# A cross-attention and mixture-of-experts layer: the last attention tile's steps reordered, expert picks from shifted logits, first weight splits moved earlier

## The diff under test

- In step 32 TensorE weighs the values of tile 31 to the end before it does the output projection of tile 30 and the logits of tile 29. VectorE divides the sums of tile 31 in the same step.
- The logits of tiles 29 to 31 are written to another PSUM bank (LB instead of PJ).
- The second normalisation of tile 31 is one VectorE instruction, instead of two on GpSimd.
- The picks are made from the logits less the row's maximum, without the softmax's sum and division. The gate of each pick comes from the exponentials: exp(l) / (1 + exp(second)).
- The first expert's first two weight quarters (w1) are split during step 33, the high parts on ScalarE and the low parts on VectorE. Of the other two (w2), the low parts are made after the first rows' low part.

```diff
--- before
+++ after
...
                     pool.wait_ge(sem("var2_made"), t - 1)
                     g.tensor_tensor(rstd2[:, u:u + 1], var2[:, u:u + 1], minus_half[:, 0:1], ALU.pow)\
                         .then_inc(sem("rstd2_made"), 1)
+                if within(t - 2, NT - 1):
...
-                a.activation(score[:, tiles, :], score[:, tiles, :], ACT.Exp).then_inc(sem("router_exp"), 1)
+                a.activation(e_all[:, tiles, :], below[:, tiles, :], ACT.Exp).then_inc(sem("router_exp"), 1)
+
+            def second_exp(part, tiles):
+                act.wait_ge(sem("second_made"), part + 1)
+                a.activation(e_second[:, tiles], second[:, tiles], ACT.Exp).then_inc(sem("router_exp"), 1)
+
+            def split_quarter(e, par, n):
+                wait(act, sem("fc2_done"), SPE * (e - 1))
+                wait(act, load_w1 if n < 2 else load_w2, 16 * (e + 1))
+                hi, lo, raw = w_parts(par, n)
+                a.activation(hi, raw, ACT.Copy).then_inc(sem("w_hi_made"), 1)
...
+                if t == NT + 1:
+                    act.wait_ge(sem("scores_done"), 2 * NT)
+                    for n in range(2):
+                        split_quarter(0, 0, n)
...
-                    a.activation(logits[:, ds(t - 3, 1), :].rearrange("p a e -> p (a e)"), banks[:, PJ, 256:256 + NE],
+                    a.activation(logits[:, ds(t - 3, 1), :].rearrange("p a e -> p (a e)"),
+                                 banks[:, PJ if t < NT else LB, 256:256 + NE],
...
             router_exp(1, LATE)
+            second_exp(0, EARLY)
+            second_exp(1, LATE)
...
-            for n in range(4):
+            for n in range(2, 4):
                 split_quarter(0, 0, n)
...
+                        if bank == LB:
+                            pe.wait_ge(sem("logits_made"), t - 3)
+                        elif within(t - 2, NT):
+                            pe.wait_ge(sem("x2_made"), t - 1)
...
+
+                transpose_probs(2)
+                if t == NT:
+                    weigh_values(1)
+                    transpose_probs(3)
+                    weigh_values(2)
+                    weigh_values(3)
+                    project()
+                    transpose_second()
+                    route(LB)
+                else:
+                    project()
+                    weigh_values(1)
+                    transpose_probs(3)
+                    transpose_second()
+                    weigh_values(2)
+                    route(PJ if t < NT else LB)
+                    weigh_values(3)
...
-            def pick_shift(tiles):
+            def pick_top(tiles):
                 dve.wait_ge(sem("logits_made"), tiles.stop)
-                then(v.tensor_reduce(tsum[:, tiles], logits[:, tiles, :], AX, ALU.max))
-                v.tensor_tensor(score[:, tiles, :], logits[:, tiles, :], over_e(tsum, tiles), ALU.subtract)\
+                then(v.tensor_reduce(top[:, tiles], logits[:, tiles, :], AX, ALU.max))
+
+            def pick_below(part, tiles):
+                v.tensor_tensor(below[:, tiles, :], logits[:, tiles, :], over_e(top, tiles), ALU.subtract)\
                     .then_inc(sem("router_shifted"), 1)
-
...
+                dve.wait_ge(sem("router_shifted"), part + 1)
+
+            def first_ranked(tiles):
+                return first_of[:].unsqueeze(1).to_broadcast([P, tiles.stop - tiles.start, NE])
+
+            def pick_first(tiles):
+                then(v.scalar_tensor_tensor(weigh[:, tiles, :], below[:, tiles, :], 0.0, first_ranked(tiles),
+                                            ALU.is_equal, ALU.mult))
+                then(v.tensor_reduce(tpick[:, 0, tiles], weigh[:, tiles, :], AX, ALU.max))
 
...
             def pick_out(part, tiles):
                 dve.wait_ge(sem("sel_made"), NR * part + 1)
-                then(v.scalar_tensor_tensor(score2[:, tiles, :], sel[:, 0, tiles], -2.0, score2[:, tiles, :],
+                then(v.scalar_tensor_tensor(below_2[:, tiles, :], sel[:, 0, tiles], -BIG, below[:, tiles, :],
                                             ALU.mult, ALU.add))
+
+            def pick_second(part, tiles):
+                v.tensor_reduce(second[:, tiles], below_2[:, tiles, :], AX, ALU.max).then_inc(sem("second_made"), 1)
+                dve.wait_ge(sem("second_made"), part + 1)
+
+            def pick_equal(tiles):
+                then(v.tensor_tensor(weigh[:, tiles, :], below_2[:, tiles, :], over_e(second, tiles), ALU.is_equal))
+
+            def pick_next(tiles):
+                then(v.tensor_tensor(weigh[:, tiles, :], weigh[:, tiles, :], first_ranked(tiles), ALU.mult))
+                then(v.tensor_reduce(tpick[:, 1, tiles], weigh[:, tiles, :], AX, ALU.max))
+
+            def first_weights_lo(n):
+                dve.wait_ge(sem("w_hi_made"), n + 1)
+                hi, lo, raw = w_parts(0, n)
+                v.tensor_tensor(lo, raw, hi.bitcast(f32), ALU.subtract).then_inc(sem("w_lo_made"), 1)
+
+            def sums_done(n):
+                dve.wait_ge(sem("pv_done"), n)
...
             def step(i, u):
                 t = 2 * i + u
...
+                if within(t - 2, NT - 1):
+                    sums_done(t - 1)
                 if t == NT:
-                    pick_sum(0, EARLY)
-                if t == NT + 1:
-                    pick_first(0, EARLY)
+                    pick_first(EARLY)
 
...
                 if t == NT:
-                    pick_share(EARLY)
-                    pick_top(0, EARLY)
-                if t == NT + 1:
                     pick_one(0, EARLY)
                     pick_out(0, EARLY)
-                    pick_top(1, EARLY)
+                    sums_done(NT)
+                if t == NT + 1:
+                    pick_second(0, EARLY)
+                    pick_equal(EARLY)
...
-                    pick_shift(EARLY)
-                if t == NT:
-                    pick_equal(0, EARLY)
+                    pick_top(EARLY)
+                    pick_below(0, EARLY)
                 if t == NT + 1:
-                    pick_equal(1, EARLY)
-                    pick_first(1, EARLY)
+                    pick_next(EARLY)
+                    dve.wait_ge(sem("rstd2_made"), NT)
+                    dve.wait_ge(sem("xn2T_done"), NT - 2)
+                    dve.wait_ge(xn_stored[u], 32 * (PAIRS - 1))
+                    v.tensor_scalar(xn2[:, u, :], xt, mv2[:, u, 0:1], rstd2[:, u:u + 1], ALU.subtract, ALU.mult)\
+                        .then_inc(sem("xn2_made"), 1)
                     pick_one(1, EARLY)
+                    for n in range(2):
+                        first_weights_lo(n)
...
-            pick_shift(LATE)
-            pick_sum(1, LATE)
-            pick_share(LATE)
-            for r in range(NR):
-                pick_top(r, LATE)
-                pick_equal(r, LATE)
-                pick_first(r, LATE)
-                pick_one(r, LATE)
-                if r == 0:
-                    pick_out(1, LATE)
-
-            then(v.tensor_tensor(tsum[:], tmax[:, 0, :], tmax[:, 1, :], ALU.add))
-            then(v.tensor_scalar_max(tsum[:], tsum[:], EPS_GATE))
-            then(v.reciprocal(trec[:], tsum[:]))
-            then(v.tensor_tensor(gates[:], tmax[:], trec[:].unsqueeze(1).to_broadcast([P, NR, NT]), ALU.mult))
+            pick_top(LATE)
+            pick_below(1, LATE)
+            pick_first(LATE)
+            pick_one(0, LATE)
+            pick_out(1, LATE)
+            pick_second(1, LATE)
+            pick_equal(LATE)
+            pick_next(LATE)
+            pick_one(1, LATE)
+
+            dve.wait_ge(sem("sel_made"), 2 * NR)
+            then(v.tensor_tensor(either[:], sel[:, 0], sel[:, 1], ALU.add))
+            dve.wait_ge(sem("router_exp"), 4)
+            then(v.tensor_scalar_add(e_two[:], e_second[:], 1.0))
+            then(v.reciprocal(e_scale[:], e_two[:]))
+            then(v.tensor_tensor(either[:], either[:], e_all[:], ALU.mult))
...
-            v.tensor_tensor(gate_2[:], sel[:, 1], gates[:, 1, :].unsqueeze(2).to_broadcast([P, NT, NE]), ALU.mult)
-            then(v.tensor_tensor(gate_e[:], sel[:, 0], gates[:, 0, :].unsqueeze(2).to_broadcast([P, NT, NE]), ALU.mult))
-            v.tensor_tensor(gate_e[:], gate_e[:], gate_2[:], ALU.add).then_inc(sem("gates_made"), 1)
+            v.tensor_tensor(gate_e[:], either[:], over_e(e_scale, slice(0, NT)), ALU.mult).then_inc(sem("gates_made"), 1)
...
-            for n in range(4):
-                dve.wait_ge(sem("w_hi_made"), n + 1)
-                hi, lo, raw = w_parts(0, n)
-                v.tensor_tensor(lo, raw, hi.bitcast(f32), ALU.subtract).then_inc(sem("w_lo_made"), 1)
...
             dve.wait_ge(sem("ids_made"), 2)
             rows_lo(0, 0)
+            for n in range(2, 4):
+                first_weights_lo(n)
             dve.wait_ge(load_b2, 16)
...
```

More of the change, by code:

```diff
@@ L49, in xattn_moe_kernel @@
     NC = NR * NT
-    EPS_LN, EPS_GATE = 1e-5, 1.1920929e-07
+    EPS_LN = 1e-5
     SCALE = float(DH) ** -0.5
@@ L91, in xattn_moe_kernel @@
```

(54 more changed lines are left out.)

## The computation

```python
x = x + attention(layernorm(x), ctx)             # 16 heads of 16
h = layernorm(x).reshape(N, D)                   # N = 4096, D = 256
scores = softmax(h @ wg)                         # E = 8
gates, idx = top_k(scores, 2)
gates = gates / clip(sum(gates, -1), EPS)        # EPS = 1.19e-07
masks = one_hot(idx, E)
loc = cumsum(masks, 0) - 1 + offsets[None]       # place in the expert's buffer
keep = loc_sel < C                               # C = 1280
buf[idx * C + loc_sel] = h                       # rows that are kept
y = silu(buf @ fc1_w.T + fc1_b) @ fc2_w + fc2_b  # hidden size 1024
res = h + sum(gates * ybuf[pos], axis=1)
out = layernorm(res) * ln_gamma + ln_beta        # second residual: x + out
```

## Baseline

| what | value |
|---|---|
| median of three runs | 799.65 us (797.29 to 800.08) |
| the profiled execution | 795.76 us, span 794.0 us |
| PE busy | 686.0 us, 86% of the span |
| DVE, ACT, POOL busy | 572.7, 395.4, 420.3 us |

### Its profile

One profiled execution on the slowest core, in us unless ns is written; L12 is line 12 of the kernel. 1 busy time (PEld: TensorE's weight loads), 2 busy tenths in 40 slices (PEclk: granted clock), 3 DMA queues, 4 the chain that ended last, 5 costly groups with the idle time before them and its releaser, 6 DMA issues.

```text
span 794.0 us, 15751 instructions
## 1 busy us (share of the span) xinstructions
PE 686.0 (86%) x5636; PEld 651.8 (82%) x5636; DVE 572.7 (72%) x1232; ACT 395.4 (50%) x901; POOL 420.3 (53%) x470
## 2 busy tenths in 40 slices
PE   4899999999999723799999998999999999999400
PEld 3689999999989612699999998999999999999400
DVE  4699898988887778366566669878697566845078
ACT  2355555555555333345345457455474445634174
POOL 5845654654653202614644667868578554632466
PEclk9799999999999855699999999999999999999855
DMA  9400111101101120504524545445455342321374
GB/s 284 158 28 28 42 35 34 42 28 40 42 33 36 42 73 24 178 11 99 104 44 97 103 88 126 72 102 120 101 114 117 47 102 50 61 32 20 43 256 165
DMA packets 55332, 63.85 MB, mean 80 GB/s; under 512 B 9296, under 2 KB 50512, under 8 KB 55120
## 3 DMA queue, kind: packets, MB, share of 16 engines
q0 software_dynamic: 15360, 21.31, 16.6%
q1 hardware_dynamic: 34784, 40.96, 15.9%
q10 hardware_dynamic: 5104, 0.44, 0.4%
HBM read 38.96 MB, written 23.72 MB: 79 GB/s over the span
## 4 chain that ended last, share of the span: by engine, by line
PE 50%; issue 17%; POOL 15%; DVE 9%; DMA 6%; ACT 1%; SPq 0%; POOLq 0%; DVEq 0%; ACTq 0%
PE banks L750 15%; PE banks L752 15%; PE banks L751 15%; POOL xn L435 4%; POOL xn L438 4%; DMA sum_rows<-y_sb,slot_ids 4%; POOL X L431 2%; POOL rstd L486 2%; PE banks L970 2%; DVE oh_lo L1359 1%; DVE z L1470 1%; POOL rstd L411 1%; DMA wq_sb<-in_wqT 1%; DMA res<-sum_rows 1%; DMA xg<-xn_rows,slot_ids 1%
## 5 line engine op out<-in xcount | busy, mean ns | idle before, releaser
L520 POOL DMA_INDIRECT sum_rows<-y_sb,slot_ids x80 | 131.7, 1647 | 169.3 <-ACT y_sb L699 138.7
L709 ACT ACTIVATE hraw<-banks,b_now 128x256 f32<-128x256 f32 x320 | 132.4, 476 | 94.6 <-PE banks L752 83.8
L750 PE MATMUL banks<-xT_hi,w_hi 128*128 128x256 f32 x560 | 161.9, 289 | 0.0
L752 PE MATMUL banks<-xT_hi,w_lo 128*128 128x256 f32 x560 | 159.0, 284 | 0.0
L751 PE MATMUL banks<-xT_lo,w_hi 128*128 128x256 f32 x560 | 158.8, 284 | 0.0
L750 PE MATMUL banks<-w_hi,h_hi 128*128 128x256 f32 x528 | 148.9, 282 | 2.2 <-DVE y_sb L1402 1.1
L751 PE MATMUL banks<-w_lo,h_hi 128*128 128x256 f32 x528 | 148.6, 281 | 0.0
L752 PE MATMUL banks<-w_hi,h_lo 128*128 128x256 f32 x528 | 148.5, 281 | 0.0
L1416 DVE TENSOR_TENSOR h_lo<-hraw,h_hi 128x512 fp32r<-128x512 f32 x160 | 116.3, 727 | 5.5
L509 POOL DMA_INDIRECT xg<-xn_rows,slot_ids x80 | 90.7, 1134 | 54.3 <-DVE slot_ids L1375 34.7
L1414 DVE CAST h_hi<-hraw 128x512 fp32r<-128x512 f32 x160 | 76.7, 480 | 50.3 <-ACT hraw L709 49.1
(11 more groups left out here) (189 smaller groups left out, 1423.7 us busy)
## 6 DMA issues: line engine op xcount, KB each, us to landing
w1raw<-in_w1T SPq DMA_DIRECT2D x8, 1024.0 KB
w2raw<-in_w SPq DMA_DIRECT2D x8, 1024.0 KB
xn_rows<-xn SPq DMA_DIRECT2D x32, 128.0 KB, 1.7
sum_rows<-xn SPq DMA_DIRECT2D x32, 128.0 KB, 1.8
out<-z SPq DMA_DIRECT2D x16, 256.0 KB, 2.2
res<-sum_rows SPq DMA_DIRECT2D x7, 512.0 KB, 7.8
X<-in_x SPq DMA_DIRECT2D x2, 1280.0 KB, 13.5
xg<-xn_rows,slot_ids POOLq DMA_INDIRECT x80
```

The source lines that it names most:

```text
L520: g.indirect_dma_start(sum_rows, bass.IndirectOffsetOnAxis(ap=slot_ids[:, st, 1, q:q + 1], axis=0), y_sb[:, u, q, :], None, bounds_check=N ...
L709: a.activation(hraw[:, j // 2, j % 2, :], banks[:, j // 2, (j % 2) * 256:(j % 2 + 1) * 256], ACT.Silu, bias=b1_now[:, (c // SPE) % 2, j:j ...
L750: t_.matmul(o, a_hi, b_hi, start=first, stop=False)
L752: return t_.matmul(o, a_lo, b_hi, start=False, stop=last)
```

## Timing with the edit

The kernel now needs 1.3% less time.

| | before | changed |
|---|---|---|
| median | 799.04 us (797.29 to 800.08, 4 runs) | 788.01 us (786.54 to 790.12, 4 runs) |
| profiled execution | 795.76 us, span 794.0 us | 790.12 us, span 788.4 us |

The kernel became faster: the ratio is 0.9866, with a 95% interval of 0.9836 to 0.9896, so 11.0 us by the medians.

The account below looks back on a forecast made before the run. A single latency chain from attention to the experts, with no engine full, was taken to set the end. Savings of 3.1 us ahead of the slot lists and 3 in the gather, 6.1 in sum, gave 793.5 us from 799.65, range 790.0 to 797.0.

Parts of the forecast that it names:

- the landing of the gathered rows: Gather before the first expert product: the rest of its 3 us gain beyond 1.7 from issuing, the least certain term.
- the last tile's logits: Tile 31 weighed earlier, one VectorE pass for two GpSimd passes: logits some 1.3 us sooner, 0.9 left after the overrun.
- the overrun of the low weight parts: Two low parts, 2.35 us on VectorE ahead of the late picks, should outlast the logits by some 0.4 us.
- The picks and the gates: Ahead of the slot lists: 11 instructions remain of 17 and a round trip, 1.4 us; one gate product for three, 0.8.
- The gather: First rows' gather, with low parts and next w1 load moved away: 3 us saved, 1.7 from issuing, the rest landing.
- The route to the slower side: High and low parts delay last logits and picks in full, 4.3 us against 2.2 saved, no gather gain: 801.8 us.

## Looking back

### Why the prediction was wrong

The direction and the place were right: a serial chain between attention and experts set the end, and it became shorter. From the first expert product to the end the eight profiled executions took 467.1 to 468.7 us, so what the chain saved did come off the whole time. The size was not right. The prediction added up 6.1 us and gave 793.5 us with a range down to 790.0; measured were 788.01 us against 799.04, 11.0 us. The terms that failed are the landing of the gathered rows (1.3 us forecast, 3.2 measured), the last tile's logits (1.3 forecast, 2.6 measured, with the cause of 1.1 us misnamed) and the overrun of the low weight parts (0.4 forecast, none measured).

The main cause of the measured gain is that this chain lost about 9.1 us up to the first expert product (62.78 to 53.64 us, counted from the reduction over the first 28 tiles' logits, the first instruction of the picks in both kernels). Its largest part, 4.4 us, is the gather of the first rows, which no longer runs beside the low weight parts and the next expert's weight loads; 2.6 us are the last tile's logits, and 2.2 us the picks and gates. With the weight split alone put back, the kernel took 793.35 us, and the first product stood 13.6 us behind the start of the slot lists, where the kernel before had 13.5 and the changed kernel 9.1.

- **The picks and the gates, 1.4 and 0.8 us: right.** From the start of the last four tiles' picks to the last pick 3.60 us became 2.23 (1.37 saved), and one gate product instead of three saved 0.79. (Of the 17 instructions that the prediction counted beside a round trip to ScalarE, VectorE has 16; the 17th is ScalarE's.)
- **The gather, 3 us forecast, 4.4 measured: the mechanism was right, the landing too small.** The prediction gave 1.7 us to issuing and the rest, 1.3, to landing; it was 1.2 and 3.2. The first two gather instructions took 1.78 and 1.69 us before and 1.29 and 1.01 in the changed kernel; the prediction's 1.7 was too much even for 1.00 each, which gives 1.5. With two low parts alone put back beside the gather, the first instruction took 1.79 us and the second transpose of gathered rows came 0.5 us later. The rest, 3.2 us, lies between the issuing and the second transpose. With both next loads (2 MB) moved beside the gather and VectorE free, that transpose came 3.2 us later (11.56 instead of 8.40 us behind the start of the slot lists); with the 1 MB load of w1 alone 1.1 us. The prediction named only that first load; the w2 load follows it and carried the larger part there. In these two runs the loads started earlier against the gather than in the kernel before, so they show that the loads delay the rows, and their exact price at the old place stays an estimate. It is the DMA engines that were shared, not a queue as the prediction has it: from 312 to 326 us of the trace before, the queue of the loads (hardware_dynamic) took 44.6% of the 16 engines' time and that of the gather (software_dynamic) 24.5%.
- **The last logits, 1.3 us forecast before the overrun, 2.6 measured: the wrong cause was named for part of it.** The prediction credited the earlier weighing of tile 31 and the fused normalisation. The fused pass gave 0.83 us (from the sum with X to the transposes of the normalised tile 3.52 became 2.69; read off the two traces, no run had it alone). Another 1.09 us is the earlier start of tile 31's output projection, and here the new order gave nothing: with TensorE's old order put back it started at 9.11 us from the picks' first instruction instead of 9.26, and the kernel took 785.63 us, within the spread of the runs. What brought it forward was the picks' new form. The old picks in step 32 began with a reduction over the exponentials, so VectorE idled 1.50 us for ScalarE with tile 30's work queued behind it. With a wait for the exponentials put back under the old order, the projection started at 10.36 us, as in the kernel before (10.35). The prediction credited TensorE's order, although the wait stood in the timeline of the kernel before. Whether the new order would protect against such a wait was not tried. The remaining 0.68 us is the projection itself, which took 0.94 us at full clock instead of 1.62 at half; the clock stayed up through it in six of eight profiled executions, in one of them under the old order, so this is not shown to belong to the change.
- **The overrun of the low parts, 0.4 us forecast: none.** They ended at 283.20 us, and the late picks started at 283.18, 0.03 us behind the last logits. With the split put back, and so without low parts ahead of them, the late picks started at 15.47 us from the picks' first instruction, in the changed kernel at 15.48: the low parts filled time in which VectorE waits anyway.
- **Left out of the sum: TensorE's clock at the first products.** Before, the granted clock stayed at its lower level (1.2 GHz, 0.21 us from product to product) for the first 25 products, 5.4 us; in the changed kernel's profile for 9 products, 2.05 us, and then 0.12 us each. The 16 products fewer at the slow pace, 0.09 to 0.10 us longer each, make about 1.5 us, most of what lies between the 9.14 us at the first product and the 10.79 us that the profiled pair differs by at the end. In the eight profiled executions this stretch lasted between 2.05 and 5.41 us without following any edit; the pair holds the shortest and the longest. So about 1.5 us of the pair's 10.79, and the 0.68 us above, are not shown to be the change's.

The route to the slower side, with the high and low parts holding up the last logits, did not come about: the logits were sooner, and the two ScalarE copies ran inside idle time.

Two pages of the Trainium skill bear on the gather's two causes. "SBUF — State Buffer" of the Trainium skill, section "SBUF: two separate sides", says that VectorE and GpSimd share one port pair under an exclusive lock, which a VectorE instruction with two SBUF inputs takes against a GpSimd one that reads SBUF, and that GpSimd, when it is locked out (the example there is a VectorE instruction in a two-port mode), cannot write its DMA descriptors. This case agrees in direction: the first gather instruction took 1.79 us beside the low parts, which have two SBUF inputs, and 1.29 us without them; the low parts themselves kept 2.35 us a pair with or without a gather beside them. That it was this port is not shown by a run. "DMA: Bandwidth & Descriptors" of the Trainium skill, section "Queues, rings and completion order", says that each DMA engine takes packets in turn from the queues for which it has work. The rows' landing is in line with that: 1.9 us after the second gather instruction with no load beside it, 3.05 with 1 MB and 5.05 with 2 MB.

### What to carry to other kernels

Where one latency chain joins two throughput stages, look at what else starts in the same microseconds: bulk loads and vector work that have slack elsewhere can cost the chain more (4.4 us of gather here) than shortening the instructions on it gives (2.2 us of picks and gates). Before crediting a reorder, find the idle time in the old trace and its releaser: an instruction placed early in an engine's fixed order can hold the next tile's work behind a wait for another engine (1.50 us here). Count from a common instruction when two profiles differ ahead of the change.

### What the runs showed of the hardware

The start of the kernel, identical code in all eight profiled executions, varied by 5.3 us up to the picks' first instruction, the reduction over the first 28 tiles' logits (262.43 to 267.70 us). Much of it goes with TensorE's clock: between 40 and 60 us the granted clock was 1.00 in two executions, which reached that instruction at 262.43 and 262.51 us, and 0.83 in the other six, which reached it between 265.01 and 267.70. The stretch in the kernel before and in the changed kernel (busy time of PE, PEld, DVE, ACT and POOL, then granted clock, DMA share and GB/s):

```profile
40.00:60.00 20.00, 18.85 (x163) 17.01 (x163) 18.79 (x45) 10.91 (x25) 8.35 (x13) 1.00 0.08 27
```

```profile
40.00:60.00 20.00, 18.78 (x137) 17.02 (x135) 14.80 (x35) 10.14 (x22) 6.60 (x10) 0.83 0.05 14
```

In these 20 us TensorE had about the same busy time in both, but the trace holds 163 matrix instructions at the higher level and 137 where part of the time was at the lower. An edit worth 1 us is therefore hard to see in the total time of this kernel, and plain in the distances inside one trace: the distance from the picks' first instruction to those of the last four tiles was 15.46 to 15.51 us in the five executions that had the new order.
